# Masks of the picked tiles: one VectorE comparison, or ScalarE distances over two batches

### Which function is being tuned?

```python
h = jax.nn.relu(edge_feat @ W1 + b1)
w = (h @ W2 + b2).reshape(e, 4, MUL, MUL)
s_e = s[src]
v_e = v[src]
m0 = ALPHA * (jnp.einsum('ei,eio->eo', s_e * sh0[:, None], w_000) + C110 * jnp.einsum('eim,em,eio->eo', v_e, sh1, w_110))
m1 = ALPHA * (jnp.einsum('ei,em,eio->eom', s_e, sh1, w_011) + jnp.einsum('eim,eio->eom', v_e * sh0[:, None, None], w_101))
out0 = jax.ops.segment_sum(m0, dst, num_segments=n)
out1 = jax.ops.segment_sum(m1.reshape(e, MUL * 3), dst, num_segments=n).reshape(n, MUL, 3)
...
x = _layernorm(x + out)
```

### Which lines change?

The key row is found on VectorE at the end of batches 0 and 4, one batch sooner. ScalarE then computes the absolute distance of each key to each row's key: the first four of eight groups at the end of its batch 0 (4), the other four at the end of batch 1 (5), and from them the masks as relu(1 - distance). The comparison on VectorE is gone, and the constants that it read shrink from 128 x 1024 int16 to 128 x 8 f32.

```diff
@@ -127,7 +127,8 @@
         x_high = sb("x_high", [P, LOWS, ROW, highs], BF16)
         x_mid = sb("x_mid", [P, LOWS, ROW, highs], BF16)
         x_low = sb("x_low", [P, LOWS, ROW, highs], BF16)
-        key_const = sb("key_const", [P, LOWS, P], I16)
+        minus_key = sb("minus_key", [P, LOWS])
+        key_distance = sb("key_distance", [P, LOWS, P], BF16)
         high_const = sb("high_const", [P, highs], I32)
         pick_nodes = sb("pick_nodes", [P, picks], I32)
         pick_high = sb("pick_high", [P, picks], I32)
@@ -178,6 +179,7 @@
         highs_found = sem("highs_found")
         nodes_in = [sem(f"nodes_in{s}") for s in range(2)]
         keys_found = sem("keys_found")
+        key_distances_done = sem("key_distances_done")
         masks_built = sem("masks_built")
         selected = sem("selected")
         picked = sem("picked")
@@ -285,7 +287,7 @@
                 sp.dma_start(to, what).then_inc(consts_in, 16)
             load_edges(0, 0)
             sp.dma_start(x_rest, x_table).then_inc(table_in, 16)
-            for to, what in ((key_const[:, :, :].rearrange("p a e -> p (a e)"), key_consts),
+            for to, what in ((minus_key[:, :], key_consts),
                              (high_const[:, :], high_consts), (pick_nodes[:, :], pick_src)):
                 sp.dma_start(to, what).then_inc(picks_in, 16)
 
@@ -551,6 +553,32 @@
                 act.activation(onehot[u % 2][:, 0:n, :], dist[:, 0:n, :], ACT.Relu,
                                bias=one_col[:, 0:1], scale=-1.0).then_inc(onehot_ready, 1)
 
+            def key_distances(k, lows):
+
+                act.wait_ge(keys_found, k)
+                act.wait_ge(picks_in, 16 * 3)
+                for low in lows:
+                    op = act.activation(key_distance[:, low, :], key_row[:, :], ACT.Abs, bias=minus_key[:, low:low + 1])
+                op.then_inc(key_distances_done, 1)
+
+            def build_masks(k, s):
+
+                act.wait_ge(key_distances_done, 2 * k)
+                act.activation(masks[s][:, :, :], key_distance[:, :, :], ACT.Relu, bias=one_col[:, 0:1],
+                               scale=-1.0).then_inc(masks_built, 1)
+
+            def masks_after(i, u, last):
+                if u == 0 and not last:
+                    key_distances(2 * i + 1, range(0, LOWS // 2))
+                if u == 1 and not last:
+                    key_distances(2 * i + 1, range(LOWS // 2, LOWS))
+                    build_masks(2 * i + 1, 1)
+                if u == 4 and not last:
+                    key_distances(2 * i + 2, range(0, LOWS // 2))
+                if u == 5 and not last:
+                    key_distances(2 * i + 2, range(LOWS // 2, LOWS))
+                    build_masks(2 * i + 2, 0)
+
             def edges(slow):
                 def step(i, first, last):
                     for u in range(batches(last)):
@@ -563,6 +591,7 @@
                             scale_rows(i, u + 1, tiles(u + 1, last))
                         if not slow:
                             one_hot(i, u, tiles(u, last))
+                        masks_after(i, u, last)
                         if first and u == 0:
                             act.wait_ge(table_split, 2)
                             act.activation(table(x_mid), x_rest, ACT.Copy).then_inc(table_split, 1)
@@ -730,15 +759,12 @@
                 dve.tensor_tensor(to, x_rest, piece[:, :, :, :].rearrange("p a c h -> p (a c h)"),
                                   ALU.subtract).then_inc(table_split, 1)
 
-            def build_masks(i, k, s):
+            def find_keys(i, k, s):
 
                 dve.wait_ge(nodes_in[s], 16 * i + 16)
                 at_least(dve, masks_built, k - 1)
                 dve.tensor_scalar(key_row[:, :], node_slot[s][:, :], KEYS - 1, None,
                                   ALU.bitwise_and).then_inc(keys_found, 1)
-                dve.wait_ge(keys_found, k)
-                dve.tensor_tensor(masks[s][:, :, :], key_row[:, :].unsqueeze(1).broadcast_to([P, LOWS, P]),
-                                  key_const[:, :, :], ALU.is_equal).then_inc(masks_built, 1)
 
             def select(i, k, u, free):
 
@@ -769,10 +795,10 @@
                     dve.wait_ge(highs_found, 2)
                 if first and u == 1:
                     subtract_piece(x_mid, x_low[:, :, :, :].rearrange("p a c h -> p (a c h)"), 3)
-                if u == 1 and not last:
-                    build_masks(i, 2 * i + 1, 1)
-                if u == 5 and not last:
-                    build_masks(i, 2 * i + 2, 0)
+                if u == 0 and not last:
+                    find_keys(i, 2 * i + 1, 1)
+                if u == 4 and not last:
+                    find_keys(i, 2 * i + 2, 0)
 
             def sum_window(i, u, n):
 
@@ -958,8 +984,7 @@
         "b2": np.tile(b2, (2, 1)),
         "self_in_w": self_in_w,
         "consts": constants(),
-        "key_consts": np.tile((np.arange(LOWS)[None, :, None] * P + np.arange(P)[:, None, None]).astype(np.int16),
-                              (1, 1, P)).reshape(P, -1),
+        "key_consts": -(np.arange(LOWS)[None, :] * P + np.arange(P)[:, None]).astype(np.float32),
         "high_consts": np.tile(np.arange(highs, dtype=np.int32), (P, 1)),
     }
```

### Where does the old version spend its time?

How to read it: one execution, slowest core, us unless ns; L and a number is a source line. 1 busy time by engine, 2 the same in 40 slices (tenths; PEclk the granted TensorE clock), 3 DMA queues, 4 the chain that set the end, 5 groups by cost and what they waited for, 6 DMA issues and landing times.

```text
span 3794.0 us, 91389 instructions
## 1 busy us (share of the span) xinstructions
PE 3539.9 (93%) x23509; PEld 1716.9 (45%) x23509; DVE 3138.1 (83%) x7867; ACT 2109.0 (56%) x7844; POOL 2801.0 (74%) x2935
## 2 busy tenths in 40 slices
PE   6999999999999999999999999999999999999997
PEld 3444444444444444444444444444444444444443
DVE  8888888888888888888888888888888888888887
ACT  5555555555555555555555555555555555555555
POOL 7777777777777777777777777777777777777772
PEclk9999999999999999999999999999999999999999
DMA  3111111111111111111111111111111111111111
GB/s 93 31 31 31 31 31 31 31 31 31 31 31 31 31 31 31 31 31 31 31 31 31 31 30 30 30 31 28 30 31 31 31 31 31 31 31 31 31 31 33
DMA packets 211480, 122.13 MB, mean 32 GB/s; under 512 B 135167, under 2 KB 185828, under 8 KB 211172
## 3 DMA queue, kind: packets, MB, share of 16 engines
q0 software_dynamic: 93792, 48.21, 9.6%
q1 hardware_dynamic: 117668, 73.69, 7.6%
HBM read 120.06 MB, written 1.60 MB: 32 GB/s over the span
## 4 chain that ended last, share of the span: by engine, by line
DVE 62%; issue 18%; DVEq 12%; PE 8%; DMA 0%; SPq 0%; ACT 0%; ACTq 0%
DVE prod L703 18%; DVE prod L713 11%; DVEq L789 9%; DVE win_sum L782 9%; DVE sum_s L720 6%; DVE inputs L698 5%; PE win_ps L410 4%; DVE v_sh L687 4%; PE pick_ps L424 3%; DVE picked_terms L746 3%; DVE acc L793 1%; DVE prod_s L692 1%; DVE prod L723 1%; DVEq L793 1%; DVE key_row L737 1%
## 5 line engine op out<-in xcount | busy, mean ns | idle before, releaser
L365 POOL DMA_INDIRECT rows<-x_rows_dram,src_slot x2931 | 2800.8, 956 | 934.4 <-issue 854.9
L537 ACT ACTIVATE inputs<-rows,sh_slot 128x32 f32<-128x32 f32 x3125 | 744.1, 309 | 1003.7 <-DVE rows L751 702.0
L410 PE MATMUL win_ps<-prod,onehot 128*64 128x360 f32 x6250 | 1120.9, 480 | 4.8 <-issue 3.1
L544 ACT ACTIVATE dist<-cst,neg_local 128x64 f32<-128x64 f32 x3125 | 822.5, 337 | 0.0
L398 PE MATMUL w_ps<-w_sb,hidden 64*128 64x256 f32 x6250 | 805.8, 377 | 1.6 <-ACT hidden L525 1.5
L703 DVE TENSOR_TENSOR prod<-w_ps,inputs 128x768 f32<-128x768 f32 x782 | 740.5, 947 | 0.0
L525 ACT ACTIVATE hidden<-hid_ps,b_sb 128x256 f32<-128x256 f32 x782 | 361.0, 462 | 659.0 <-PE hid_ps L383 657.4
L398 PEld LDWEIGHTS w_ps<-w_sb,hidden 64*128 64x128 f32 x6250 | 604.1, 190 | 63.0 <-ACT hidden L525 2.9
L410 PEld LDWEIGHTS win_ps<-prod,onehot 128*64 128x64 f32 x6250 | 380.0, 136 | 532.7 <-issue 529.6
L793 DVE TENSOR_TENSOR acc<-acc,win_ps 40x64 f32 x782 | 171.5, 219 | 514.6 <-issue 453.1
L424 PE MATMUL pick_ps<-x_high,masks 128*128 128x384 bf16 (+1 forms) x1552 | 547.0, 352 | 0.4
(11 more groups left out here) (66 smaller groups left out, 1817.9 us busy)
## 6 DMA issues: line engine op xcount, KB each, us to landing
feat_slot<-feat_dram SPq DMA_DIRECT2D x196, 256.0 KB
rows<-x_rows_dram,src_slot POOLq DMA_INDIRECT x2931, 2.4
sh_slot<-sh_dram SPq DMA_DIRECT2D x196, 32.0 KB
node_slot<-pick_keys_dram SPq DMA_DIRECT2D x194, 32.0 KB
src_slot<-src_dram SPq DMA_DIRECT2D x196, 8.0 KB
y_sb<-x_table_dram SPq DMA_DIRECT2D x1, 1664.0 KB, 10.4
dst_sb<-dst_dram SPq DMA_DIRECT2D x1, 1568.0 KB, 6.4
acc<-x_cols_dram SPq DMA_DIRECT2D x1, 1200.0 KB
```

Source lines behind the costliest of these rows:

```text
L365: pool.indirect_dma_start(out=rows[:, u, t, :], out_offset=None, in_=x_rows, in_offset=bass.IndirectOffsetOnAxis(ap=src_slot[u // LOAD][:, ...
L410: mm = pe.matmul(to, hot[:, t, :], terms[:, t, :, :, :], start=t < 2, stop=t + 2 >= n)
L537: op = act.activation(inputs[u % 2][:, t, 0:ROW], rows[:, u, t, :], ACT.Copy, scale=sh_slot[u // LOAD][:, u % LOAD, t, 0:1])
L544: op = act.activation(dist[:, t, :], iota, ACT.Abs, bias=neg_local[:, bass.ds((UNROLL * i + u) * TILES + t, 1)])
```

### How fast was the old version?

| | |
|---|---|
| time, median of 3 (lowest to highest) | 3796.35 us (3796.21 to 3796.56) |
| profiled execution, its span | 3795.77 us, 3794.0 us |
| TensorE busy | 3539.9 us (93%) |
| VectorE busy | 3138.1 us (83%) |
| ScalarE busy | 2109.0 us (56%) |
| GpSimd busy | 2801.0 us (74%), of it 2800.8 us in 2931 gathers |
| key row, L737, and masks, L740, on VectorE, medians of 194 | 187 ns, 693 ns |
| ScalarE, mean of one: distances of 64 columns L544, one-hot of 256 L551, hidden Relu of 256 L525 | 337, 494, 462 ns |

### What was expected?

TensorE was taken as the bound, busy 3539.9 of 3794.0 us. New ScalarE waits of 1.1 to 1.4 us a pick against about 1.09 us gave net +0.1 us, 194 times, some 20 us slower: 3815 us, range 3745 to 3890.

### Did it help?

Faster: a run takes 1.6% less time than it did.

The changed kernel takes 3733.31 us (median of 4, 3732.5 to 3733.88) against 3796.28 us beside it: ratio 0.9835, interval 0.9818 to 0.9852.

What follows compares the result with a forecast made beforehand.

Steps and rivals of the forecast that it cites:

- at most 134 us to win: VectorE's burst: taking the 0.69 us comparison out of it, for 194 picks, saves at most 134 us.
- Where it hurts: ScalarE's program order: the hidden Relu ends late behind the new work, so TensorE's weights matmul loses 0.1 and about 1.0 us.
- Sum per pick: 1.1 to 1.4 us of new waits for ScalarE, against about 1.09 us: TensorE's waits: new ones for ScalarE against old ones for VectorE, hidden or gone; net +0.1 us a pick, 194 times.
- the first hidden Relu of a pick: ScalarE, behind the key row and first distances: ends near 1973.6 against 1973.51 wanted, 0.1 us lost, more where VectorE is later.
- its way to the other side: ScalarE's operations overlap, hidden Relus only 0.5 us late, VectorE's relief shows: about 0.5 us a pick won, 3700 us; faster 0.32.
- GpSimd's floor: GpSimd's gathers with their 0.30 us gaps fill about 3680 us and would not let all of the 134 us through.

Runs made afterwards that it cites:

- run 31: Not a follow-up run: the words come from "Over the run 31 us of waiting", 31 us counted in the weights matmul's records over the whole execution.

### Why was the prediction wrong?

The main cause of the measured 63 us: the 0.69 us comparison is out of VectorE's burst (mask, select and sum in one batch), and TensorE no longer waits for the window sum behind it. With no mask work on any engine, and two gathers of 30 left out so that GpSimd could keep up, the kernel took 3663.5 us against 3798.1 us: 134.6 us, as much as the comparison's whole time. ScalarE's new work takes 69 us of it back; the changed kernel with the same two gathers left out took 3732.5 us.

- **What binds, and what the comparison costs.** The prediction took TensorE as the bound, with 1.09 us of waits a pick behind VectorE's burst, and at most 134 us to win. That held: with no mask work at all those waits fell from 211.1 to 77.5 us, and the time by 134.6 us.
- **What ScalarE's work takes.** Foreseen were 1.25 us for four distances and 1.1 us for the wide Relu, measured 1.27 and 1.15. The Trainium skill, ScalarE: Activation LUTs, "What ACT_TABLE_LOAD costs", has about 280 ns + 0.833 ns a column for an activation whose bias is a pointer, an estimate of 387 ns for 128 columns and 1133 ns for 1024. The trace agrees, with 387 and 1148 ns.
- **Where it hurts.** It was to be the hidden Relu, which stands behind the new work in ScalarE's program order. That held: TensorE's wait for it rose from 1.5 to 121.7 us, and its matmul's records by 31.2 us.
- **The step that failed: the size of the new waits, "Sum per pick: 1.1 to 1.4 us of new waits for ScalarE, against about 1.09 us".** They were measured at 0.79 us, against 1.07 us that went. The forecast had the first hidden Relu of a pick 0.1 us late and more where VectorE is later, and the second 1.0 us late; TensorE lost 0.1 us and 0.7 us on average. Two things were wrong in it. The second lateness was taken against the old start of its matmul, so that it already held the 0.1 us of the first, and the sum counted this twice. And the start of ScalarE's chain, the key row behind VectorE's accumulate, was read off the schedule of the kernel before. In the changed kernel TensorE is held up by the Relus while VectorE, free of its comparison, is not: at the two picks of an iteration the accumulate ends 1.49 and 2.01 us before TensorE's bias matmul (the one just ahead of the weights matmul), against 1.06 and 1.60 us in the kernel before (means of 60 iterations). These 0.4 us come off the lateness: at the pick with the larger lead the first Relu ended 0.25 us early and the second cost 0.7 us.
- **The same with the comparison put back** beside ScalarE's work: the lead is 1.07 us again at one pick (1.88 us at the other), the new waits are 1.16 us a pick, inside the forecast on average, the window-sum waits are 4.4 us in all, and the time is 3798.0 us, as before. So the forecast of the waits was about that of a kernel with both works in it: it credited the relief by taking the old waits away, and did not let it act on the new ones.
- **The two delays do not add.** ScalarE's work costs 69 us without the comparison and 0 with it; the comparison costs 134.6 us without ScalarE's work, and 3798.0 - 3733.3 = 65 us with it. They run side by side between the same matmuls of TensorE, and with both the time is that of the longer one alone. Exchanging the longer (134.6) for the shorter (69) wins the difference. The prediction named overlap as its way to the other side, but overlap of ScalarE's operations among themselves, with Relus 0.5 us late and 3700 us; VectorE's relief did show, but the overlap that decided is that of VectorE's work with ScalarE's.
- **GpSimd's floor** was forecast to keep part of the gain back. It does not reach the changed kernel, which took the same time with two gathers fewer an iteration. Below it, it does: without mask work and with all gathers the kernel stops at 3710.5 us, where ScalarE waits 1138.9 us for rows.
- **Not the cause:** a disturbance of GpSimd by the comparison. Gathers were slower beside it (mean 956 ns, then 949 ns), but in the kernel before GpSimd still had 38 us of pauses, and ScalarE waited for gathered rows once. The Trainium skill, SBUF — State Buffer, "Who interferes with whom", states that a VectorE instruction with two SBUF inputs contends with a GpSimd instruction that reads SBUF. An f32 multiply with two SBUF inputs in the comparison's place left the mean at 954 ns, which fits that, and the time at 3799.1 us. With both works in the kernel it is open: the gathers took 972 ns, GpSimd had no pause, and part of the 65 us may be theirs.

Which part of ScalarE's work makes the 69 us is not settled. Without its wide Relu the kernel took 3725.7 us, 8 us less, and the wait moved from the second hidden Relu to the first and to the window sum; but that run kept exactly the pace of the gathers, 37.45 us for 30 of them, so that the wide Relu may be worth more. How the rest divides between the wait for the key row and the distances themselves was not tried, and 6 us of the difference between the spans of the kernel before and the changed one lie outside the waits that were summed.

### What carries over to other kernels?

When work moves from one engine to another and both release the same third engine, do not subtract the old wait from a new wait that was read off the old timeline: move the old work away first, see where the new chain's inputs then fall, and only then size the new wait. When two lateness figures lie on one chain, take the second against the delayed start, or count the last one alone. Delays that run side by side can count by the longer one, so ask what each costs with the other absent; a pair of kernels, neither and both, shows it at once. And look for the next floor before reading such a pair: an engine that never pauses, as GpSimd here, need not bind the kernel and still hides what a further step would win, even where nobody is seen to wait for its data.

### What was not expected of the hardware?

- GpSimd's gathers, 0.94 us each with gaps of 0.30 us, ran without a pause through the changed kernel and did not bind it: half an iteration took 18.76 us in the steady loop, and 15 gathers took as much with their gaps, a few of them lengthened to about 1.0 us. With two gathers fewer the loop took the same. With no mask work the gathers' pace held the kernel, through waits for rows.
- A key row on VectorE that starts 0.2 to 0.4 us before the end of a gather ends together with that gather, in every run: one of the two of an iteration took 0.28 us in the changed kernel and 0.30 us without the wide Relu, in place of 0.195 us. One that starts earlier in the gather is not lengthened. Through it, so the trace is read here, the gathers can set the pace of a loop although the rows are there in time, as in the run without the wide Relu. The profile shows no wait for it, only the longer instruction.
- Gathers beside the comparison can take longer: with both works 99 of 2931 took over 1.2 us, in the changed kernel, which has no comparison, 4.
- The recorded duration of the weights matmul grew with the wait before it: eight of them span 1.03 us when on time and 1.13 to 1.14 us when the hidden Relu came late. Over the run 31 us of waiting are counted in these records, and a count of the idle time alone misses them.
